# A two-layer transformer on one core: GpSimd's mask products wait for the end of VectorE's step

## The chip, the cores and the metric

The kernel runs on one core of one Trainium2 chip. The time is the device time of the whole program in microseconds (us), read on the chip; the kernel before took 189.35 us as the median of three runs (189.24 to 190.22). A core has TensorE (matrix products, PE in the rows), VectorE (DVE), ScalarE (ACT), GpSimd (POOL) and SyncE (SP, which here only issues transfers). Each runs its own instructions strictly in order and meets the others at semaphores. SBUF is the memory that all engines use; PSUM receives TensorE's results.

## The reference, cut to what matters

The input is 16 rows of 64 tokens of width 128. Six blocks follow one another, in two layers: self-attention with rotary positions, cross-attention, feed-forward; then self-attention, cross-attention and feed-forward of a second kind, with gates on the first and the last. All arithmetic is float32. The change touches the second layer's attention blocks, which compute this (16 heads of width 8):

```
x_norm = modulate(_ln(x), shift_a, scale_a)
qkv = x_norm @ W_qkv + b_qkv
attn_w = softmax(einsum('bhqd,bhkd->bhqk', q, k) * scale)
attn_out = einsum('bhqk,bhkd->bqhd', attn_w, v) @ W_proj + b_proj
x = x + gate_a[:, None] * attn_out
q_c = _ln(x) @ W_qc + b_qc
kv_c = _ln(context) @ W_kvc + b_kvc
c_attn_w = softmax(einsum('bhqd,bhsd->bhqs', q_c, k_c) * scale)
x = x + c_attn_out @ W_cproj + b_cproj
```

Here `_ln` subtracts the mean and divides by the root of variance plus epsilon. In the cross-attention block it is taken of x and of the context, so two norms per step where the others have one.

## The kernel before, in words

The work is cut into 48 items. Item g is one pair of batch rows (128 tokens, one per partition) in one block: 0 to 7 are SELF0, 8 to 15 CROSS0, 16 to 23 FFN0, 24 to 31 SELF1, 32 to 39 CROSS1, 40 to 47 FFN1. The items run in a software pipeline: every engine has its own loop over steps t, and at step t it works on several items at different stages. No scheduler is at work: the order of each engine is the order in which its loop calls the functions, and the steps of the engines are held together by semaphores alone, so one engine may be ahead of another. 

VectorE's step t, in this order: `column_maxima(t - 3)` reduces the scores in PSUM to `mk` (L745); `invert_sums` and `divide` of item t - 5 read PSUM (L768, L777); `join_maxima(t - 3)` makes two small instructions `mx` from `mk` (L755, both inputs in SBUF); `gate_output(t - 6)` makes `gy` where the item has a gate (L811); `add_residual(t - 6)` updates x (L821); `normalise(t + 1)` makes `z` from x (and from the context in CROSS1) with mean and reciprocal deviation (L713); `statistics(t + 2)` ends the step with `stats`, `mv` and `var` (L695, L698, L701), each once or, in CROSS1, twice. The last instruction signals `var_done`. `norms_before(g)` counts the norms of all items ahead of g.

GpSimd's step t: `spread_q(t - 2)` makes the mask products `QM` (L424): the queries of an item, repeated eight times, times a 0/1 mask that keeps one head each, in two instructions of 128 x 512 elements, one per batch row. Before them it waits that the queries are there (`qk_copied`, signalled by ScalarE in the second layer, `qk_summed` by VectorE in the first) and that the QM buffer, one of three, has been read. Then `invert_deviation(t + 1)` turns var into `rstd` with a power of -1/2 (L433, one or two one-column instructions); then `add_bias(t - 2)` adds a bias row to x (L455), in SELF1 and FFN1 after a product of gate and bias (L451).

ScalarE copies queries and keys from PSUM into `qkT` (L541, `add_qk_bias`), takes the exponentials `P` (L579) and modulates the inputs. TensorE makes scores from QM and the keys (L866, `scores`); the maxima `mx` go by a transfer to the row tile `flat` and are subtracted in the scores by one more product (L984); then follow values, output and the next projections.

So item g passes GpSimd's mask products in step g + 2, and in the same step GpSimd makes rstd of item g + 3, which VectorE needs late in its step g + 2. The variance of item g + 3 is the last thing in VectorE's step g + 1.

Of the kernel before, what the change touches and what calls it, by code (L numbers as in the profile page):

```python
# [111 lines left out]
def attention_index(g):  # L112

    block, pair = divmod(g, PAIRS)
    return sum(k in ATTN for k in KINDS[:block]) * PAIRS + (pair if KINDS[block] in ATTN else 0)
# [7 lines left out]
def plain_index(g):  # L123

    block, pair = divmod(g, PAIRS)
    return sum(k in (SELF1, CROSS1) for k in KINDS[:block]) * PAIRS + (pair if KINDS[block] in (SELF1, CROSS1) else 0)


def rope_index(g):
    block, pair = divmod(g, PAIRS)  # L130
    return sum(k in ROPE for k in KINDS[:block]) * PAIRS + (pair if KINDS[block] in ROPE else 0)
# [12 lines left out]
def build(nc, x_d, ctx_d, ctxT_d, condT_d, w_d, lnw_d, wmod_d, vec_d, row_d, const_d, few_d, out_d):  # L144
    with ExitStack() as stack:
# [6 lines left out]
        def sem(name):  # L152
            return stack.enter_context(nc.semaphore(name))
# [84 lines left out]
        var_done = sem("var_done")  # L238
# [39 lines left out]
        def kind(g):  # L278
            return KINDS[g // PAIRS]

        def steps():
            return range(-2, N_ITEMS + LAST_LAG)

        def valid(g):
            return 0 <= g < N_ITEMS

        def attn(g):
            return valid(g) and kind(g) in ATTN
# [4 lines left out]
        def wait(eng, signal, count):  # L293

            if count > 0:
                eng.wait_ge(signal, count)
# [17 lines left out]
        def half_of(head_half, b):  # L314

            return (head_half + b) % 2
# [3 lines left out]
        def gated_before(g):  # L320
            block, pair = divmod(g, PAIRS)
            return sum(k in (SELF1, FFN1) for k in KINDS[:block]) * PAIRS + (pair if KINDS[block] in (SELF1, FFN1) else 0)
# [3 lines left out]
        def biased_before(g):  # L326
            return max(0, g - FFN0 * PAIRS)

        def scaled(g):

            return 2 <= g < FFN0 * PAIRS

        def norms_before(g):

            return g + min(max(g - CROSS1 * PAIRS, 0), PAIRS)
# [61 lines left out]
        @block.gpsimd  # L397
        def _(pool):

            nc.gpsimd.memset(VM[:], 0.0).then_inc(zeroed, 1)  # L400
            nc.gpsimd.memset(minus_half[:], -0.5).then_inc(zeroed, 1)
            pool.wait_ge(zeroed, 2)
            for h2 in range(2):
                for b in range(2):
                    at = 64 * half_of(h2, b)
                    nc.gpsimd.memset(VM[at:at + 64, :, b, :, VC * h2 + HD:VC * h2 + VC], 1.0).then_inc(den_set, 1)
            pool.wait_ge(den_set, 4)

            hp_mask = const[:, C_HP:C_HP + 8].unsqueeze(2).broadcast_to([128, 8, S])

            def spread_q(g):

                a = attention_index(g)
                if a == 0:
                    pool.wait_ge(loaded["const"], 16)

                wait(pool, s_done, a - 2)
                if kind(g) in ROPE:
                    wait(pool, qk_summed, rope_index(g) + 1)
                else:  # L420
                    wait(pool, qk_copied, plain_index(g) + 1)
                for b in range(2):
                    q = qkT[:, a % 3, 0, b, :].unsqueeze(1).broadcast_to([128, 8, S])
                    nc.gpsimd.tensor_tensor(QM[:, a % 3, b], q, hp_mask, ALU.mult).then_inc(qm_ready, 1)  # L424

            def invert_deviation(g):

                before = norms_before(g)
                if g >= 2:
                    wait(pool, z_ready, norms_before(g - 1))  # L430
                for i in range(1 + (kind(g) == CROSS1)):
                    wait(pool, var_done, before + i + 1)
                    nc.gpsimd.tensor_tensor(rstd[:, g % 2, i:i + 1], var[:, g % 2, i:i + 1], minus_half[:],  # L433
                                            ALU.pow).then_inc(rstd_done, 1)
                if scaled(g):
                    pool.wait_ge(rstd_done, before + 1)
                    nc.gpsimd.tensor_scalar(shift[:, g % 2:g % 2 + 1], mv[:, g % 2, 0, 0:1], rstd[:, g % 2, 0:1], -1.0,
                                            ALU.mult, ALU.mult).then_inc(shift_ready, 1)

            def add_bias(g):  # L440

                p, n = g % PAIRS, biased_before(g)
                if n == 0:
                    pool.wait_ge(loaded["bias"], 16)
                wait(pool, z_ready, norms_before(g) + 1)
                bias = bias_rep[:, BIASES[kind(g)]]
                if kind(g) in (SELF1, FFN1):
                    m = gated_before(g)
                    pool.wait_ge(gate_loaded, 32)
                    wait(pool, biased, n)  # L450
                    nc.gpsimd.tensor_tensor(gated_bias[:, m % 2], gate_rep[:, p, 0 if kind(g) == SELF1 else 1], bias,  # L451
                                            ALU.mult).then_inc(bias_gated, 1)
                    pool.wait_ge(bias_gated, m + 1)
                    bias = gated_bias[:, m % 2]
                nc.gpsimd.tensor_tensor(x[:, p], x[:, p], bias, ALU.add).then_inc(biased, 1)  # L455

            def set_context_ones():

                pool.wait_ge(rstd_done, 2)
                pool.wait_ge(ctx_zeroed, 1)  # L460
                for h2 in range(2):
                    for b in range(2):
                        at = 64 * half_of(h2, b)
                        nc.gpsimd.memset(ctx_VM[at:at + 64, :, b, :, VC * h2 + HD:VC * h2 + VC], 1.0).then_inc(ctx_den_set, 1)
                pool.wait_ge(ctx_den_set, 4)

            for t in steps():
                if attn(t - 2):
                    spread_q(t - 2)
                if valid(t + 1):  # L470
                    invert_deviation(t + 1)
                if t == 0:
                    set_context_ones()
                if valid(t - 2) and kind(t - 2) in BIASES:
                    add_bias(t - 2)
# [689 lines left out]
```

## Time and profile before

| what | us |
|---|---|
| median of 3 runs | 189.35 |
| profiled execution, its own time | 189.45 |
| its span in the trace | 187.6 |
| VectorE busy in the span | 153.0 (82%) |
| TensorE busy | 168.4 (90%) |
| GpSimd busy | 122.5 (65%) |
| the 64 mask products | 65.8, mean 1.049 each |

The granted clock of TensorE is at its full level (2.4 GHz) in all 40 slices of the page. A timeline row gives the start in us from the span's start, the length in us, engine and line, operation, the tile written and the tiles read, their sizes and "xN" for N instructions merged in one row; in brackets stands idle time of the engine ahead of it and what released it, where the profile sees one. A length runs from start to completion, and the next instruction may start before it is over. A wait for several semaphores is put down to the one that came last by the profile, which can name an engine that was not the one. The second self-attention block lies at about 97 to 120 us, the second cross-attention block at about 115 to 165 us.

### The profile page before, as it was taken

Reading aid. Unit: us, or ns where it says so; the run is one execution under the profiler, and the core shown is the slowest. Engines: PE = TensorE matmul, PEld = TensorE weight load, DVE = VectorE, ACT = ScalarE, POOL = GpSimd, SP = SyncE. Lnnn points to the kernel's source line nnn. Section 1 sums busy time; section 2 is a strip of 40 time slices with the busy share of each in tenths; the row PEclk is TensorE's granted clock in tenths of the full one; section 3 lists DMA queues with packets and bytes.
Section 4 is the critical chain, followed back from the end, with each engine's and each line's share of the span. In section 5 each row is a group of like instructions: output and inputs, shape, how many; then the busy total and the mean of one; then the engine's idle time right before and its main releaser. Section 6 shows DMA issues by size and latency. Waiting matters only on the chain. (4 is left out here: it accounts for less than half of the span.)

```text
span 187.6 us, 8038 instructions
## 1 busy us (share of the span) xinstructions
PE 168.4 (90%) x3038; PEld 119.0 (63%) x3038; DVE 153.0 (82%) x501; ACT 125.4 (67%) x361; POOL 122.5 (65%) x196
## 2 busy tenths in 40 slices
PE   6999988999989998899999798986799999898994
PEld 2575655666655564679996455654566656577993
DVE  5479989999999999887626979999999998968533
ACT  3746966776566455476888778666667778469861
POOL 4457566668876876324439979997688877834720
PEclk9999999999999999999999999999999999999999
DMA  4996000000000000000900000000000000000101
GB/s 111 372 402 216 5 5 5 7 2 7 5 7 7 5 5 2 9 5 11 211 8 0 5 4 9 5 7 5 2 7 5 2 5 10 5 7 0 31 28 56
DMA packets 8749, 7.51 MB, mean 40 GB/s; under 512 B 2916, under 2 KB 7432, under 8 KB 8712
## 3 DMA queue, kind: packets, MB, share of 16 engines
q1 hardware_dynamic: 8240, 6.90, 12.4%
q8 instruction: 24, 0.39, 0.9%
q10 hardware_dynamic: 472, 0.11, 0.5%
q14 instruction: 13, 0.11, 0.2%
HBM read 6.21 MB, written 0.54 MB: 36 GB/s over the span
## 5 line engine op out<-in xcount | busy, mean ns | idle before, releaser
L424 POOL TENSOR_TENSOR QM<-qkT,const 128x512 f32<-128x512 f32 x64 | 65.8, 1049 | 30.3 <-DVE qkT L737 17.6
L579 ACT ACTIVATE P<-ST_ps 128x1024 f32<-128x1024 f32 x32 | 32.8, 1025 | 39.3 <-PE ST_ps L984 39.3
L433 POOL TENSOR_TENSOR rstd<-var,minus_half 128x1 f32<-128x1 f32 x56 | 30.9, 557 | 22.2 <-DVE var L701 22.2
L745 DVE TRANSPOSE_TENSOR_REDUCE mk<-ST_ps 128x32 f32<-128x1024 f32 x32 | 40.0, 1249 | 1.7 <-PE ST_ps L866 1.1
L866 PE MATMUL QK_ps<-xnT,w 128*128 128x128 f32 x224 | 32.6, 281 | 0.6 <-ACT hT L600 0.5
L984 PE MATMUL ST_ps<-flat,negsel 128*128 128x512 f32 x64 | 23.4, 447 | 7.6 <-DMA flat<-mx 7.2
L866 PEld LDWEIGHTS QK_ps<-xnT,w 128*128 128x128 f32 x224 | 29.0, 196 | 1.5 <-issue 1.2
L866 PE MATMUL ST_ps<-QM,qkT 64*64 64x512 f32 x192 | 26.9, 614 | 1.1 <-ACT P L579 1.0
L866 PEld LDWEIGHTS O_ps<-VM,P 128*32 128x32 f32 x1536 | 15.4, 110 | 18.4 <-issue 18.3
L522 ACT ACTIVATE xnT<-T_ps,mod_shift,mod_scale 128x64 f32<-128x64 f32 x72 | 25.3, 408 | 1.2 <-PE T_ps L901 0.6
L713 DVE TENSOR_SCALAR z<-x,mv,rstd 128x128 f32<-128x128 f32 x34 | 13.1, 385 | 7.3 <-POOL rstd L433 6.4
L866 PE MATMUL O_ps<-VM,P 128*32 128x18 f32 x1536 | 17.7, 187 | 0.3 <-ACT oT L588 0.3
L984 PEld LDWEIGHTS ST_ps<-flat,negsel 128*128 128x128 f32 x64 | 9.5, 188 | 11.0 <-DMA flat<-mx 10.6
L755 DVE TENSOR_TENSOR mx<-mk 32x32 fp32r<-32x32 f32 x64 | 14.5, 226 | 2.0
L557 ACT ACTIVATE VM<-QK_ps 64x64 f32<-64x64 f32 x64 | 14.3, 223 | 0.6
L901 PE MATMUL T_ps<-const,z 128*128 128x128 f32 x56 | 14.6, 283 | 0.0
L695 DVE BATCH_NORM_STATS2 stats<-x 128x6 f32<-128x128 f32 x48 | 13.6, 284 | 0.8 <-DMA x<-in_x 0.8
L866 PE MATMUL VY_ps<-w,oT 128*128 128x128 f32 x64 | 12.4, 275 | 0.0
L1013 PE MATMUL O_ps<-const,o 128*128 128x128 f32 x32 | 9.5, 298 | 3.0 <-DVE o L777 3.0
L901 PEld LDWEIGHTS T_ps<-const,z 128*128 128x128 f32 x56 | 7.9, 141 | 6.1 <-DVE z L713 1.8
L600 ACT ACTIVATE hT<-QK_ps,vec 128x128 f32<-128x128 f32 x32 | 9.2, 369 | 2.8 <-PE QK_ps L866 2.8
L866 PEld LDWEIGHTS VY_ps<-w,oT 128*128 128x128 f32 x64 | 9.7, 192 | 1.8
(87 smaller groups left out, 292.5 us busy)
## 6 DMA issues: line engine op xcount, KB each, us to landing
w<-in_w SPq DMA_DIRECT2D x2, 512.0 KB, 7.7
gate_rep<-gate_rows SPq DMA_DIRECT2D x2, 512.0 KB, 6.1
ctxT<-in_ctxT SPq DMA_DIRECT2D x1, 512.0 KB, 6.4
w<-in_w SPq DMA_DIRECT2D x2, 256.0 KB, 7.4
ctx<-in_ctx SPq DMA_DIRECT2D x1, 512.0 KB, 10.1
flat<-mx SPq DMA_DIRECT2D x32, 8.0 KB
out_x<-x SPq DMA_DIRECT2D x8, 64.0 KB, 1.5
w<-in_w SPq DMA_DIRECT2D x1, 448.0 KB, 5.7
```

Source lines behind the costliest of these rows:

```text
L424: nc.gpsimd.tensor_tensor(QM[:, a % 3, b], q, hp_mask, ALU.mult).then_inc(qm_ready, 1)
L433: nc.gpsimd.tensor_tensor(rstd[:, g % 2, i:i + 1], var[:, g % 2, i:i + 1], minus_half[:], ALU.pow).then_inc(rstd_done, 1)
L522: i = nc.scalar.activation(xnT[:, g % 3, 0, b], T_ps[:, S * b:S * b + S], ACT.Identity, scale=mod_scale[:, k, 2 * p + b:2 * p + b + 1], bi ...
L557: i = nc.scalar.activation(VM[at:at + 64, m % 4, b, :, VC * h2:VC * h2 + HD], value_tile(g)[64 * b:64 * b + 64, 64 * h2:64 * h2 + 64].rear ...
L579: nc.scalar.activation(P[:, a % 2].rearrange("p b h s -> p (b h s)"), ST_ps[:, 1024 * (a % 2):1024 * (a % 2) + 1024], ACT.Exp, scale=SCALE ...
L695: nc.vector.bn_stats(stats[:, g % 2, i], src[:, p]).then_inc(stats_done, 1)
L713: nc.vector.tensor_scalar(z[:, g % 2, i], src[:, p], mv[:, g % 2, i, 0:1], rstd[:, g % 2, i:i + 1], ALU.subtract, ALU.mult).then_inc(z_rea ...
L745: nc.vector.tensor_reduce(mk[:, a % 2], ST_ps[:, 1024 * (a % 2):1024 * (a % 2) + 1024].rearrange("p (j q) -> p q j", q=32), AX.X, ALU.max, ...
L755: nc.vector.tensor_tensor(mx[32 * c:32 * c + 32, a % 2], mk[64 * c:64 * c + 32, a % 2], mk[64 * c + 32:64 * c + 64, a % 2], ALU.max).then_ ...
L866: return nc.tensor.matmul(out, lhsT, rhs, start=first, stop=last)
L901: mm = nc.tensor.transpose(T_ps[:, 128 * i:128 * i + 128], z[:, g % 2, i], ident)
L984: i = nc.tensor.matmul(ST_ps[:, at:at + 512], negsel[:, b], flat[:, a % 2], start=False, stop=True, skip_group_check=True)
```

## The change

In the branch for items of SELF1 and CROSS1 one wait is added ahead of the two mask products:

```diff
                 else:
                     wait(pool, qk_copied, plain_index(g) + 1)
+                    wait(pool, var_done, norms_before(g + 4))
                 for b in range(2):
```

`norms_before(g + 4)` counts all norms up to and with item g + 3. It is the same count that `invert_deviation(g + 3)`, behind the products on GpSimd, waits for with its last norm. Nothing else is changed: the same instructions stand in the same order on all engines, and lines below 421 have a number greater by one.

On GpSimd in the CROSS1 block, from the products of one item to its bias (QM mask products, rstd reciprocal deviations of the item three ahead, x the residual stream), before:

```order
L424 TENSOR_TENSOR QM<-qkT,const 128x512 [waits qk_copied,s_done]
L424 TENSOR_TENSOR QM<-qkT,const 128x512
L433 TENSOR_TENSOR rstd<-var,minus_half 128x1 [waits var_done,z_ready]
L433 TENSOR_TENSOR rstd<-var,minus_half 128x1 [waits var_done]
L455 TENSOR_TENSOR x<-x,bias_rep 128x128 [waits z_ready]
```

and the same place now:

```order
L425 TENSOR_TENSOR QM<-qkT,const 128x512 [waits var_done,qk_copied,s_done]
L425 TENSOR_TENSOR QM<-qkT,const 128x512
L434 TENSOR_TENSOR rstd<-var,minus_half 128x1 [waits var_done,z_ready]
L434 TENSOR_TENSOR rstd<-var,minus_half 128x1 [waits var_done]
L456 TENSOR_TENSOR x<-x,bias_rep 128x128 [waits z_ready]
```

The first product has the condition var_done beside its two others; no row has moved.

In the SELF1 block, on GpSimd, with the gated bias, before:

```order
L424 TENSOR_TENSOR QM<-qkT,const 128x512 [waits qk_copied,s_done]
L424 TENSOR_TENSOR QM<-qkT,const 128x512
L433 TENSOR_TENSOR rstd<-var,minus_half 128x1 [waits var_done,z_ready]
L451 TENSOR_TENSOR gated_bias<-gate_rep,bias_rep 128x128 [waits biased,gate_loaded,z_ready]
L455 TENSOR_TENSOR x<-x,gated_bias 128x128 [waits bias_gated]
```

and now:

```order
L425 TENSOR_TENSOR QM<-qkT,const 128x512 [waits var_done,qk_copied,s_done]
L425 TENSOR_TENSOR QM<-qkT,const 128x512
L434 TENSOR_TENSOR rstd<-var,minus_half 128x1 [waits var_done,z_ready]
L452 TENSOR_TENSOR gated_bias<-gate_rep,bias_rep 128x128 [waits biased,gate_loaded,z_ready]
L456 TENSOR_TENSOR x<-x,gated_bias 128x128 [waits bias_gated]
```

Here too only the condition on the first product is new.

## Rows read from the trace of the kernel before

**Rows 1.** Stretches: us, busy us (instructions) by engine, cross-attention steps, TensorE clock, DMA.
```profile
core 0: us, PE busy (x) PEld busy (x) DVE busy (x) ACT busy (x) POOL busy (x), PEclk, DMA share, GB/s
131.66:148.01 16.35, 14.28 (x339) 9.51 (x337) 15.48 (x61) 11.71 (x36) 13.21 (x20) 1.00 0.03 5
```

**Rows 2.** Timeline, VectorE: start, us, line, operation, [idle before]; one cross-attention step.
```profile
135.74 1.25 DVE L745 TRANSPOSE_TENSOR_REDUCE mk<-ST_ps 128x32 f32<-128x1024 f32 x1
...
137.49 0.40 DVE L755 TENSOR_TENSOR mx<-mk 32x32 fp32r<-32x32 f32 x2
137.92 0.29 DVE L811 TENSOR_TENSOR gy<-VY_ps,gate_rep 128x128 f32<-128x128 f32 x1
138.30 0.29 DVE L821 TENSOR_TENSOR x<-x,gy 128x128 f32<-128x128 f32 x1
138.51 0.34 DVE L713 TENSOR_SCALAR z<-x,mv,rstd 128x128 f32<-128x128 f32 x1
138.77 0.34 DVE L713 TENSOR_SCALAR z<-ctx,mv,rstd 128x128 f32<-128x128 f32 x1
...
139.63 0.27 DVE L701 TENSOR_SCALAR var<-mv 128x1 f32<-128x1 f32 x2
139.83 1.25 DVE L745 TRANSPOSE_TENSOR_REDUCE mk<-ST_ps 128x32 f32<-128x1024 f32 x1
```

**Rows 3.** Timeline, GpSimd, the same step.
```profile
134.82 2.10 POOL L424 TENSOR_TENSOR QM<-qkT,const 128x512 f32<-128x512 f32 x2 [1.52 <-PE ST_ps L866]
136.89 1.06 POOL L433 TENSOR_TENSOR rstd<-var,minus_half 128x1 f32<-128x1 f32 x2
137.92 0.45 POOL L455 TENSOR_TENSOR x<-x,bias_rep 128x128 f32<-128x128 f32 x1
138.91 2.10 POOL L424 TENSOR_TENSOR QM<-qkT,const 128x512 f32<-128x512 f32 x2 [0.54 <-PE ST_ps L866]
```

**Rows 4.** Timeline, ScalarE: keys and queries of item 34.
```profile
138.15 0.62 ACT L541 ACTIVATE qkT<-QK_ps,vec 128x128 f32<-128x128 f32 x2
```

**Rows 5.** Timeline of GpSimd, then VectorE: one-norm steps near the end.
```profile
155.20 2.05 POOL L424 TENSOR_TENSOR QM<-qkT,const 128x512 f32<-128x512 f32 x2 [1.03 <-PE ST_ps L866]
157.20 0.55 POOL L433 TENSOR_TENSOR rstd<-var,minus_half 128x1 f32<-128x1 f32 x1
...
162.86 0.55 POOL L433 TENSOR_TENSOR rstd<-var,minus_half 128x1 f32<-128x1 f32 x1 [0.84 <-DVE var L701]
...
157.86 0.40 DVE L713 TENSOR_SCALAR z<-x,mv,rstd 128x128 f32<-128x128 f32 x1
...
158.71 0.15 DVE L701 TENSOR_SCALAR var<-mv 128x1 f32<-128x1 f32 x1
...
162.56 0.15 DVE L701 TENSOR_SCALAR var<-mv 128x1 f32<-128x1 f32 x1
```

**Rows 6.** Timeline of GpSimd, then VectorE: where the two overlap.
```profile
104.48 2.04 POOL L424 TENSOR_TENSOR QM<-qkT,const 128x512 f32<-128x512 f32 x2
...
124.71 2.05 POOL L424 TENSOR_TENSOR QM<-qkT,const 128x512 f32<-128x512 f32 x2
...
105.89 0.89 DVE L755 TENSOR_TENSOR mx<-mk 32x32 fp32r<-32x32 f32 x2
...
124.75 1.08 DVE L713 TENSOR_SCALAR z<-ctx,mv,rstd 128x128 f32<-128x128 f32 x1
...
129.87 1.06 DVE L713 TENSOR_SCALAR z<-ctx,mv,rstd 128x128 f32<-128x128 f32 x1
```

**Rows 7.** Timeline of GpSimd, then VectorE: the second self-attention block.
```profile
101.02 2.04 POOL L424 TENSOR_TENSOR QM<-qkT,const 128x512 f32<-128x512 f32 x2
...
112.75 2.05 POOL L424 TENSOR_TENSOR QM<-qkT,const 128x512 f32<-128x512 f32 x2 [0.60 <-ACT qkT L541]
...
101.06 0.15 DVE L701 TENSOR_SCALAR var<-mv 128x1 f32<-128x1 f32 x1
...
116.87 0.27 DVE L701 TENSOR_SCALAR var<-mv 128x1 f32<-128x1 f32 x2
```

**Rows 8.** Timeline, TensorE: scores of item 34.
```profile
141.86 1.09 PE L866 MATMUL ST_ps<-QM,qkT 64*64 64x512 f32 x8
```

## The prediction

> **Names.** Item g is one pair of batch rows in one block; g = 24 to 31 is SELF1, 32 to 39 CROSS1, 40 to 47 FFN1. v(k) is the end of the last variance of item k (L701), Q(g) the start of the first of the two mask products of item g (L424), mk, mx, x, z the tiles of VectorE's step, M the start of mk. The change makes Q(g) wait for v(g+3), which ends VectorE's step ahead.
>
> **What bounds the kernel now.** I read the stretch view of the cross-attention steps first: in 131.66 to 148.01 us, four steps, VectorE is busy 15.48 of 16.35 us, TensorE 14.28, GpSimd 13.21 [rows 1]. Then VectorE's own timeline: one step runs from mk at 135.74 to mk at 139.83, 4.09 us, and no row in it shows idle time [rows 2]. So VectorE's instruction stream sets the step, and GpSimd beside it has room. GpSimd's rows show how: QM(33) starts at 134.82 and QM(34) at 138.91, both with idle time ahead of them [rows 3]. The page names TensorE as the releaser, but qkT(34) by ScalarE ends at 138.15 + 0.62 = 138.77, 0.14 ahead of QM(34) [rows 4]; that is the wait that ends last. The order on GpSimd matters: QM(g), then the reciprocal deviations rstd(g+3) (one, or two where item g+3 is in CROSS1), then the bias. VectorE's z(g+3) needs rstd(g+3), and the next variance follows z. Today the products are already over when VectorE gets to z: QM(33) ends at 134.82 + 2.10 = 136.92, both rstd at 137.95, and the first z starts at 138.51 [rows 2, 3].
>
> **What the change adds.** No arithmetic, no transfer, no moved instruction: one more condition on 16 pairs of products. Queued behind the waiting products are rstd, bias, and the next item's products. VectorE waits for rstd, TensorE's scores wait for QM.
>
> *Where it bites.* v(37) is the variance at 139.63 + 0.27 = 139.90; QM(34) would start 0.15 behind it, at 140.05, against 138.91: 1.14 later [rows 2, 3]. The 0.15 is the gap from the variance that ends at 162.56 + 0.15 = 162.71 to the rstd that waited for it, 162.86 [rows 5]. For a few items (24, 27, 28, 38, 39) qkT comes later than v(g+3), and the wait is free at first; QM(28), at 112.75, is one released by ScalarE [rows 7].
>
> *The loop that it closes.* Once Q(g) waits for v(g+3), the path v(k), QM(k-3), rstd(k), z(k), statistics, v(k+1) is a ring with no slack from another step. Its pieces:
> - v(k) to Q: 0.15 [rows 5].
> - Q to the first rstd: 2.00, from 155.20 to 157.20 [rows 5]. The pair in rows 3 takes 2.07 there (134.82 to 136.89); I take 2.00, since the later place lies under mk, which reads PSUM, rather than under z, and the pairs at 104.48 and 112.75 also took 2.04 and 2.05 in all [rows 6, 7].
> - a second rstd, where item k is in CROSS1: 1.06 - 0.55 = 0.51 [rows 3, 5].
> - rstd's start to z's start: 0.66, from 157.20 to 157.86 [rows 5].
> - z to the end of the next variance: 158.86 - 157.86 = 1.00 for one norm [rows 5]. With two norms, 138.77 to 139.90 is 1.13, and 0.06 or 0.07 more for a z that had to wait (0.40 us long against 0.34) [rows 2, 5]: 1.20. From two norms to one: 1.00.
>
> Steps with two norms in both: 0.15 + 2.00 + 0.51 + 0.66 + 1.20 = **4.52 us**, against 4.09. From two to one (v39 to v40): 4.32. One and one: **3.81 us**.
>
> *Does VectorE's own stream take longer still?* M lies 0.07 ahead of v (139.83, 139.90), so Q is M + 0.22 and the second product runs until M + 2.26, over the mx pair that starts at M + 1.75 (137.49) [rows 2]. The trace shows what this does: mx at 105.89 takes 0.89 for two instead of 0.40 and ends at 106.78, 2.30 behind the products' start at 104.48, that is 0.26 behind their end [rows 6]. So mx ends at M + 2.52 instead of M + 2.15, and the stream becomes 4.09 + 0.37 = 4.46. The ring's 4.52 is longer by a hair and sets the step.
>
> *The start of the stretch.* Q(25) was 101.02; v(28) ends at 101.06 + 0.15 = 101.21, so it becomes 101.36, +0.34 [rows 7]. mx there ends 2.30 behind Q, so the maxima, their transfer, the exponentials and the qkT behind them go 0.34 later. QM(27) and QM(28), which ScalarE releases, pass on the same 0.34 and no more. v(32) was 116.87 + 0.27 = 117.14 and becomes 117.48 [rows 7].
>
> *The sum.* From v(32): seven steps of 4.52 (to v39), one of 4.32, three of 3.81 (to v43) are 31.64 + 4.32 + 11.43 = 47.39. Before, v(32) to v(43) took 162.71 - 117.14 = 45.57 [rows 5, 7]. This includes two steps that the change shortens: z at 124.75 and at 129.87 took 1.08 and 1.06 instead of 0.34, caught by the first product of a pair (QM(31) at 124.71) [rows 6]; later products no longer meet z. So the stretch grows by 1.82, with the start 2.16. The last mk comes right behind v(43), every later maxima, weighing and FFN product queues behind it on TensorE in order, and nothing shows slack that takes the lag back: I carry all of it.
>
> *What hides the rest.* Scores(34) start at 141.86, M + 2.03 [rows 8]. The first half of QM is ready at M + 1.3, the second at M + 2.26, while the scores' second half begins at 2.03 + 0.55 (half of 1.09). TensorE waits for nothing new. If that cover of 0.3 us were gone, the delay would still have to eat the rest of VectorE's step before mk is late.
>
> **A rule against a row.** The mx pair at 137.49 runs while the second rstd is in flight (137.40 to 137.95), and takes its plain 0.40 [rows 2, 3]; so a one-element rstd holds up no two-input instruction of VectorE, while a 512-element product does (rows 6). The Trainium skill, SBUF — State Buffer, section "SBUF: two separate sides", says that VectorE (in a two-port mode or with two SBUF inputs) and GpSimd lock a shared port pair, that the first to start has it for the whole instruction, and that the other is fully blocked. The trace agrees for products against mx and z, not for rstd against mx. By the page's rule, read to the letter, the residual x would be held by rstd too, and the outcome would be the second rival below.
>
> **Rivals.**
> 1. *Forecast: the ring at 4.52.* The profiled execution took 189.45 (span 187.6 and 1.85 around it), 0.10 over the median 189.35. 189.45 + 2.16 = 191.61, on the median's scale 191.5. Ends: each of the 11 passes could be 0.05 shorter, and the 0.34 at the start not carried: 0.9 less, 190.6. With 2.07 for the pair as in rows 3: 11 x 0.07 = 0.8 more, 192.3.
> 2. *The first z is caught too.* With gate and residual as in rows 2 (mx end, +0.03 gy, +0.38 x, +0.21 z), the first z starts at Q + 2.92, and the bias, 1.03 behind rstd (136.89, 137.92 [rows 3]), at Q + 3.04 with two rstd. A z that starts 0.14 ahead of GpSimd's instruction is free (138.77 against 138.91 [rows 2, 3]); one 0.04 behind it waits for its end (124.75, ending 0.08 behind the first of the pair [rows 6]). The margin of 0.12 is thin. If it fails, the first z ends at the bias's end + 0.08, Q + 3.57, the second follows at 3.49, and the statistics start at Q + 3.75 instead of 3.50: +0.25 in the four steps g = 32 to 35. In g = 29 to 31 a second bias instruction follows and catches the second z: +0.53 in three. Together 4 x 0.25 + 3 x 0.53 = 2.6: 194.1. It decides if x slips by 0.1 us.
> 3. *Faster: only the two stalls go.* The long z cost 0.74 + 0.72 = 1.46 [rows 6]; without a longer step the time would be 187.9. This needs a ring no longer than the old step, thus products and rstd that fit in 4.09: the pair would have to take 1.57 instead of 2.00. Every pair in the rows takes 2.04 to 2.10, so against.
> 4. *Nothing happens:* v(g+3) is there before qkT(g) in all the steps, or a later wait swallows the lag: 189.35. Against: rows 2 to 4 put it 1.13 behind.
>
> **Chances.** Forecast 0.62; rival 2 and what lies between 0.20; rival 3 0.06; rival 4 0.05; a lag partly taken back between 190.3 and 190.6, or over 194.1, 0.07. The likeliest is 191.5. The range of 8 in 10 takes the forecast's ends and rival 2: 190.6 to 194.1. Half a per cent, 0.95 us, is what a measurement of this kernel tells from no change. Faster 0.06, same 0.06, slower 0.88.
>
> **What the profile after would show.** QM rows of g = 29 to 37 that start 0.15 behind var, with VectorE as the releaser; mk to mk at 4.5 us in the cross-attention steps; mx pairs of 0.7 to 0.8 us there; z after a wait for rstd, 0.40 long; no z of 1 us. A first z of over 0.5 us means rival 2. A step of 4.1 us, or z with no wait, would break the ring. I would be wrong above all if the 2.00 of the pair or the 0.15 of the wait were other in the new place: each 0.1 us is 1.1 us in the total.

## The result: 194.55 us against 189.3, slower by 2.7%

| | before | changed |
|---|---|---|
| median, us | 189.3 (189.04 to 190.22, 4 runs) | 194.55 (194.28 to 195.0, 4 runs) |
| ratio | | 1.0272, interval 1.0253 to 1.0291 |
| profiled execution: span, own time | 187.6, 189.45 | 192.5, 194.28 |

The direction was right, the size was not: 191.5 was forecast, with a range to 194.1. The time lies just above the range, by the second of the rivals.

The page of the changed kernel, for the two groups of VectorE that grew (busy us, mean ns of one instruction, idle ahead of them), and for GpSimd's products; then the two groups as they were before:

```profile
L425 POOL TENSOR_TENSOR QM<-qkT,const 128x512 f32<-128x512 f32 x64 | 65.4, 1044 | 35.7 <-DVE qkT L738 17.8
...
L714 DVE TENSOR_SCALAR z<-x,mv,rstd 128x128 f32<-128x128 f32 x34 | 14.8, 436 | 7.4 <-POOL rstd L434 6.4
L756 DVE TENSOR_TENSOR mx<-mk 32x32 fp32r<-32x32 f32 x64 | 18.7, 292 | 2.0
```

```profile
L713 DVE TENSOR_SCALAR z<-x,mv,rstd 128x128 f32<-128x128 f32 x34 | 13.1, 385 | 7.3 <-POOL rstd L433 6.4
...
L755 DVE TENSOR_TENSOR mx<-mk 32x32 fp32r<-32x32 f32 x64 | 14.5, 226 | 2.0
```

The products take what they took (65.8 us in all before, 65.4 now), though GpSimd idles longer ahead of them (30.3 us before, 35.7 now). One `mx` instruction went from a mean of 226 ns to 292, one z from 385 to 436. VectorE's busy time grew from 153.0 to 158.6 us with the same instructions, so it does no more work: it is held inside its instructions.

Four cross-attention steps by the stretch view, the answer to [rows 1]:

```profile
core 0: us, PE busy (x) PEld busy (x) DVE busy (x) ACT busy (x) POOL busy (x), PEclk, DMA share, GB/s
132.57:151.77 19.20, 16.40 (x341) 10.55 (x339) 18.33 (x62) 11.83 (x36) 13.97 (x20) 1.00 0.02 4
```

19.20 us for what took 16.35: 4.80 us a step in place of 4.09. TensorE's granted clock is at its full level in both. VectorE's timeline of one such step, the answer to [rows 2]:

```profile
137.37 1.25 DVE L746 TRANSPOSE_TENSOR_REDUCE mk<-ST_ps 128x32 f32<-128x1024 f32 x1
...
139.12 0.80 DVE L756 TENSOR_TENSOR mx<-mk 32x32 fp32r<-32x32 f32 x2
139.95 0.29 DVE L812 TENSOR_TENSOR gy<-VY_ps,gate_rep 128x128 f32<-128x128 f32 x1
140.33 0.29 DVE L822 TENSOR_TENSOR x<-x,gy 128x128 f32<-128x128 f32 x1
140.54 0.65 DVE L714 TENSOR_SCALAR z<-x,mv,rstd 128x128 f32<-128x128 f32 x1
141.11 0.34 DVE L714 TENSOR_SCALAR z<-ctx,mv,rstd 128x128 f32<-128x128 f32 x1
...
141.98 0.27 DVE L702 TENSOR_SCALAR var<-mv 128x1 f32<-128x1 f32 x2
142.17 1.25 DVE L746 TRANSPOSE_TENSOR_REDUCE mk<-ST_ps 128x32 f32<-128x1024 f32 x1
```

and GpSimd's, the answer to [rows 3]:

```profile
137.61 2.04 POOL L425 TENSOR_TENSOR QM<-qkT,const 128x512 f32<-128x512 f32 x2 [1.31 <-DVE var L702]
139.62 1.07 POOL L434 TENSOR_TENSOR rstd<-var,minus_half 128x1 f32<-128x1 f32 x2
140.65 0.46 POOL L456 TENSOR_TENSOR x<-x,bias_rep 128x128 f32<-128x128 f32 x1
142.42 2.05 POOL L425 TENSOR_TENSOR QM<-qkT,const 128x512 f32<-128x512 f32 x2 [1.31 <-DVE var L702]
```

Read the two together. The variance ends at 141.98 + 0.27 = 142.25, and the products of the next item start 0.17 behind it, with VectorE named as the releaser. The `mx` pair at 139.12 takes 0.80 and ends at 139.92, 2.31 behind the products' start at 137.61: it waits for the second product. Then comes what the forecast took as free: the first z starts at 140.54 and takes 0.65. The bias started at 140.65, 0.11 *behind* it, and ends at 141.11; z ends at 141.19. The z was held although it started first by the profile.

In SELF1, where two bias instructions stand behind rstd, the second z, which starts 0.08 ahead of the second one, is held too; the step is 5.08 us (mk from 122.42 to 127.50):

```profile
122.42 1.25 DVE L746 TRANSPOSE_TENSOR_REDUCE mk<-ST_ps 128x32 f32<-128x1024 f32 x1
...
125.58 0.65 DVE L714 TENSOR_SCALAR z<-x,mv,rstd 128x128 f32<-128x128 f32 x1
126.15 0.61 DVE L714 TENSOR_SCALAR z<-ctx,mv,rstd 128x128 f32<-128x128 f32 x1
...
127.50 1.25 DVE L746 TRANSPOSE_TENSOR_REDUCE mk<-ST_ps 128x32 f32<-128x1024 f32 x1
```

```profile
125.69 0.46 POOL L452 TENSOR_TENSOR gated_bias<-gate_rep,bias_rep 128x128 f32<-128x128 f32 x1
126.23 0.46 POOL L456 TENSOR_TENSOR x<-x,gated_bias 128x128 f32<-128x128 f32 x1
```

The last mk moved from 162.64 to 167.62 us, and the span's end from 187.6 to 192.5: 4.98 and 4.9, so all of the lag reached the end.

### The profile page after: what moved, and what is told of

Read it like the earlier page. It is cut to its first block and busy times, and to the rows that moved or that the text cites. A ratio compares the mean times of both kernels' runs of the same rounds, so it can differ in the third digit from the quotient of the medians.

```text
span 192.5 us, 8038 instructions
## 1 busy us (share of the span) xinstructions
PE 171.8 (89%) x3038; PEld 120.9 (63%) x3038; DVE 158.6 (82%) x501; ACT 125.5 (65%) x361; POOL 122.3 (64%) x196
## 5 line engine op out<-in xcount | busy, mean ns | idle before, releaser
L425 POOL TENSOR_TENSOR QM<-qkT,const 128x512 f32<-128x512 f32 x64 | 65.4, 1044 | 35.7 <-DVE qkT L738 17.8
L867 PE MATMUL ST_ps<-QM,qkT 64*64 64x512 f32 x192 | 29.7, 614 | 1.2 <-ACT P L580 1.0
L714 DVE TENSOR_SCALAR z<-x,mv,rstd 128x128 f32<-128x128 f32 x34 | 14.8, 436 | 7.4 <-POOL rstd L434 6.4
L756 DVE TENSOR_TENSOR mx<-mk 32x32 fp32r<-32x32 f32 x64 | 18.7, 292 | 2.0
L867 PEld LDWEIGHTS ST_ps<-QM,qkT 64*64 64x64 f32 x192 | 7.0, 131 | 6.6 <-ACT P L580 2.5
```

Source lines behind the costliest of these rows:

```text
L714: nc.vector.tensor_scalar(z[:, g % 2, i], src[:, p], mv[:, g % 2, i, 0:1], rstd[:, g % 2, i:i + 1], ALU.subtract, ALU.mult).then_inc(z_rea ...
L756: nc.vector.tensor_tensor(mx[32 * c:32 * c + 32, a % 2], mk[64 * c:64 * c + 32, a % 2], mk[64 * c + 32:64 * c + 64, a % 2], ALU.max).then_ ...
L867: return nc.tensor.matmul(out, lhsT, rhs, start=first, stop=last)
```

## The experiments

Each is one edit of the kernel before or of the changed one. "The wait" is the added `wait(pool, var_done, norms_before(g + 4))`. Medians and ratios are against the kernel before on the same chip.

### Which block pays

```diff
-                    wait(pool, var_done, norms_before(g + 4))
+                    if kind(g) == SELF1:
+                        wait(pool, var_done, norms_before(g + 4))
```

> The wait stands only in the SELF1 block (items 24 to 31). Theory (the ring variance, products, rstd, z, variance sets the step; its price is the step's growth, part of it a z held by the bias): the changed kernel's variances were late by 0.9 us at the end of that block (126.63 to 127.57), so about +0.9 us, 190.2. Rival (the lateness of the products themselves is what costs, through TensorE's scores): these eight products wait about as long in sum as the other eight, so about half of the 5.2 us, near 192.

Measured: 190.32 us, ratio 1.0042 (1.0025 to 1.0059), thus +0.9 us. With CROSS1 in place of SELF1 in this edit:

> The wait stands only in the CROSS1 block (items 32 to 39). Theory of the ring: from the variance of item 34 on the changed kernel needs 40.12 us to that of item 43, the kernel before 36.08, so +4.0 us, 193.3. Rival (lateness at the scores): about half of the 5.2 us, near 192.

Measured: 192.77 us, ratio 1.0152 (1.0127 to 1.0178), +3.3 us. The split is uneven, as the steps' lengths say and as an even cost for each late product does not. But I had set the border wrongly: the step from the variance of item 34 to that of item 35 is gated by the products of item 31, the last of SELF1. In the cross-only kernel that step took 126.78 to 131.16, 4.38 us, where the changed kernel has 5.07; this is 0.7 of the difference between 4.0 and 3.3. The two parts sum to 4.2 us, not 5.2; this step is 0.7 of what is missing. In the profiled executions the last mk stands 1.09 us later than before for the self-attention part and 3.59 for the cross-attention part, 4.68 together against 4.98 for the changed kernel, so there less is missing than in the medians.

### A wait that is always over

```diff
-                    wait(pool, var_done, norms_before(g + 4))
+                    wait(pool, var_done, norms_before(g + 3))
```

> A control: the same extra wait on var_done, but for the variance of item g+2 in place of g+3, a step older and always there. All theories that need lateness: 189.3, no change within 0.3%. If a third condition on the product costs by itself (16 waits), the time rises by more than 0.5 us.

Measured: 189.46 us against 189.5, ratio 1.0016 (0.9991 to 1.004). The condition as such costs nothing that this measurement can tell; 16 more waits are not the cause.

### The wait moved 0.8 us earlier

```diff
-                    wait(pool, var_done, norms_before(g + 4))
+                    wait(pool, z_ready, norms_before(g + 3))
```

> The products wait for the last z of item g+2 (z_ready) in place of the variance of item g+3, which comes about 0.8 us later. The ring then runs z, products, rstd, z: 0.15 + 2.00 + 0.51 + 0.66 + 0.4 = 3.7 us with two norms, under VectorE's 4.09. Ring theory: no slower step, and the products can no longer catch a z of 1 us: 188 to 189.5. If any tie of the products to VectorE's step costs, most of the 5 us remain: over 192.

Measured: 189.42 us, ratio 0.9986 (0.9966 to 1.0007). The products are tied to VectorE's step as before, only earlier in it, and the 5 us are gone. But the steady step is 4.32 us, not 4.09 (mk at 134.81 and 139.13). One step's x and the bias:

```profile
141.74 0.47 DVE L822 TENSOR_TENSOR x<-x,gy 128x128 f32<-128x128 f32 x1
```

```profile
140.58 1.06 POOL L434 TENSOR_TENSOR rstd<-var,minus_half 128x1 f32<-128x1 f32 x2
141.61 0.46 POOL L456 TENSOR_TENSOR x<-x,bias_rep 128x128 f32<-128x128 f32 x1
```

The residual x takes 0.47 in place of 0.29: the bias at 141.61 ends at 142.07, and x, which reads two tiles in SBUF, at 142.21. That is 0.18 of the 0.23; the `mx` pair, at 0.44, has 0.04 more. What the two steps without a caught z gained (mk at 130.49 in place of 131.66), the steady steps gave back.

### The bias out of z's way

This is the run for the miss. The changed kernel, and in `add_bias`:

```diff
+                if kind(g) in (SELF1, CROSS1):
+                    wait(pool, z_ready, norms_before(g + 4))
                 bias = bias_rep[:, BIASES[kind(g)]]
```

> The changed kernel, and GpSimd's bias instructions of SELF1 and CROSS1 also wait until VectorE's z of item g+3 are done, so that none can meet them. If the bias behind the second rstd holds the first z (and in SELF1 the gated sum the second), the step with two norms falls from 4.80 and 5.08 to the ring's bare 4.5 us: 2.0 to 2.6 us less than the changed kernel, 192.0 to 192.6. If it is the rstd in flight that holds z, or the ring's length is otherwise 4.8, nothing changes: 194.5 or a little over.

Measured: 192.88 us, ratio 1.0159 (1.0133 to 1.0184): 1.7 us less than the changed kernel, short of the 2.0 to 2.6 expected. VectorE's step:

```profile
136.36 1.25 DVE L748 TRANSPOSE_TENSOR_REDUCE mk<-ST_ps 128x32 f32<-128x1024 f32 x1
...
138.11 0.80 DVE L758 TENSOR_TENSOR mx<-mk 32x32 fp32r<-32x32 f32 x2
...
139.53 0.34 DVE L716 TENSOR_SCALAR z<-x,mv,rstd 128x128 f32<-128x128 f32 x1
139.79 0.34 DVE L716 TENSOR_SCALAR z<-ctx,mv,rstd 128x128 f32<-128x128 f32 x1
...
140.85 1.25 DVE L748 TRANSPOSE_TENSOR_REDUCE mk<-ST_ps 128x32 f32<-128x1024 f32 x1
```

```profile
138.61 1.06 POOL L434 TENSOR_TENSOR rstd<-var,minus_half 128x1 f32<-128x1 f32 x2
140.28 0.45 POOL L458 TENSOR_TENSOR x<-x,bias_rep 128x128 f32<-128x128 f32 x1 [0.60 <-DVE z L716]
141.10 2.04 POOL L425 TENSOR_TENSOR QM<-qkT,const 128x512 f32<-128x512 f32 x2 [0.37 <-DVE var L704]
```

Both z take 0.34, and the step is 4.49 us, where the forecast had 4.52 for the ring and 4.46 for VectorE's stream. So the bias is what held z. Whether the rstd in flight could hold a z as well, these rows do not tell: the pair ends at 139.67, and a z let go 0.08 behind that would be over by its plain end, 139.87, all the same. A row of the changed kernel tells it: the z at 154.67, with the rstd pair in flight from 154.01 to 155.07, takes 0.35; let go 0.08 behind the pair it would have taken 0.49.

The two z say one thing more. In the one-norm steps of the changed kernel z waits for rstd: it starts 0.33 behind x (158.70 and 159.03) and takes 0.40. Here the first z starts 0.21 behind x (139.32), the second 0.26 behind the first, and both take 0.34, as in the kernel before: none waited, so the step is not shown to be set by the path through rstd. VectorE's own stream, with `mx` held by the late products, leads to the second z at 139.79; the second rstd, at 139.13, with its 0.66 leads to 139.79 too. Both paths begin at the late products, and in this trace they cannot be told apart by length.

The `mx` pair still takes 0.80. What is short of the expected gain is lost around SELF1, where two bias instructions behind z push the next products back: `mx` takes 0.9 to 1.2 in the two-norm steps there, which are 4.60 to 4.89 us long.

### Where is the edge?

The changed kernel, and the bias waits for the residual x, just ahead of the first z:

```diff
+                if kind(g) in (SELF1, CROSS1):
+                    wait(pool, x_ready, g - 3)
                 bias = bias_rep[:, BIASES[kind(g)]]
```

> The changed kernel, and the bias also waits for the residual x of item g-4, which ends about 0.1 us before the first z starts. The bias then starts 0.23 us behind the first z in place of 0.11. If 0.23 is enough for z to be free, the first z takes 0.34 in place of 0.65 and only the second is held: steps of 4.67 in place of 4.80 and 5.08, about 1.7 us less than the changed kernel, 192.8. If z is still caught at 0.23, the statistics start later still and the time is 194.5 to 195.5.

Measured: 193.07 us, ratio 1.0191 (1.0168 to 1.0215), 1.5 us less than the changed kernel. In the steady step the first z has 0.23 us of lead on the bias and is free (0.34), the second starts 0.03 behind it and is held (0.51); mk runs from 136.45 to 141.11, 4.66 us against the 4.67 expected:

```profile
139.62 0.34 DVE L716 TENSOR_SCALAR z<-x,mv,rstd 128x128 f32<-128x128 f32 x1
139.88 0.51 DVE L716 TENSOR_SCALAR z<-ctx,mv,rstd 128x128 f32<-128x128 f32 x1
```

```profile
139.85 0.46 POOL L458 TENSOR_TENSOR x<-x,bias_rep 128x128 f32<-128x128 f32 x1
```

The same run holds two z with a lead of 0.10 and 0.11, with opposite ends. VectorE, then GpSimd:

```profile
112.59 0.63 DVE L716 TENSOR_SCALAR z<-x,mv,rstd 128x128 f32<-128x128 f32 x1
...
157.70 0.35 DVE L716 TENSOR_SCALAR z<-x,mv,rstd 128x128 f32<-128x128 f32 x1
```

```profile
112.69 0.46 POOL L454 TENSOR_TENSOR gated_bias<-gate_rep,bias_rep 128x128 f32<-128x128 f32 x1 [0.20 <-issue]
...
157.81 0.55 POOL L458 TENSOR_TENSOR x<-x,bias_rep 128x128 f32<-128x128 f32 x1 [0.21 <-DVE x L824]
```

At 112.59 z loses and takes 0.63; at 157.70 it wins, takes 0.35, and the bias pays instead, 0.55 in place of 0.46. So a lead of 0.10 to 0.11 us by these rows is on the edge; in both cases GpSimd had been idle for 0.2 us ahead of it, so that is not what decides. What does was not found.

### rstd ahead of the products

The kernel before, with the two calls in GpSimd's step exchanged for SELF1 and CROSS1:

```diff
+                rstd_first = attn(t - 2) and kind(t - 2) in (SELF1, CROSS1)
-                if attn(t - 2):
+                if attn(t - 2) and not rstd_first:
                     spread_q(t - 2)
                 if valid(t + 1):
                     invert_deviation(t + 1)
+                if rstd_first:
+                    spread_q(t - 2)
```

> The kernel before, with rstd(g+3) ahead of the products of item g in SELF1 and CROSS1. Products start behind the variance, as in the changed kernel, even 0.5 to 1.1 us later, but rstd and z no longer wait for them: the ring is open. If the ring alone were the cause, the step would be VectorE's 4.1 us and the time 189 to 190. If what the products overlap counts too, they now run from about M + 1.3 to M + 3.3, over mx, x and z: mx and z are held for about 1 us, the step is 5 to 5.5 us and the time 196 to 201.

Measured: 198.67 us, ratio 1.0497 (1.0468 to 1.0526), inside the second expectation. rstd no longer waits for a product, and the kernel is slower than the changed one. The step is 5.15 us (138.67 to 143.82):

```profile
138.67 1.25 DVE L748 TRANSPOSE_TENSOR_REDUCE mk<-ST_ps 128x32 f32<-128x1024 f32 x1
...
140.43 1.45 DVE L758 TENSOR_TENSOR mx<-mk 32x32 fp32r<-32x32 f32 x2
...
142.29 0.29 DVE L824 TENSOR_TENSOR x<-x,gy 128x128 f32<-128x128 f32 x1
142.50 0.34 DVE L716 TENSOR_SCALAR z<-x,mv,rstd 128x128 f32<-128x128 f32 x1
```

```profile
138.76 1.07 POOL L433 TENSOR_TENSOR rstd<-var,minus_half 128x1 f32<-128x1 f32 x2 [1.66 <-DVE var L704]
139.79 2.04 POOL L424 TENSOR_TENSOR QM<-qkT,const 128x512 f32<-128x512 f32 x2
141.79 0.46 POOL L455 TENSOR_TENSOR x<-x,bias_rep 128x128 f32<-128x128 f32 x1
```

The excess over the kernel before, 1.06 us a step, is in one place: the `mx` pair takes 1.45 us in place of 0.40, until the products from 139.79 to 141.83 are over; x and z come after them and take their plain 0.29 and 0.34. I had also expected z to be held; it was not. So late products cost without the path from the products to rstd: the variance releases rstd and the products, the products hold `mx`, and `mx` holds back x, z and the next variance. This is a loop as well, closed by the hold of `mx` in place of rstd.

### Other starts for the products, and fewer bias instructions

First the wait for the last z for the products of items 30, 31 and 32 alone, on the kernel before:

```diff
+                    if g in (30, 31, 32):
+                        wait(pool, z_ready, norms_before(g + 3))
```

> The kernel before; the products of items 30, 31 and 32 alone wait for the last z of item g+2, so that they can't catch a z (1.08 and 1.06 us in the kernel before). The other steps keep their 4.09 us. The run in which all products waited for z had mk at 130.49 in place of 131.66: about -1.1 us, 188.2. If the products of item 33 on fall into another place in VectorE's step once the stalls are gone, the gain is lost again: 189.4.

Measured: 189.35 us against 189.5, ratio 0.9996 (0.9981 to 1.0011): nothing. The caught z was only passed on to the first product without the wait:

```profile
133.67 1.06 DVE L715 TENSOR_SCALAR z<-ctx,mv,rstd 128x128 f32<-128x128 f32 x1
```

```profile
133.57 2.08 POOL L426 TENSOR_TENSOR QM<-qkT,const 128x512 f32<-128x512 f32 x2 [0.23 <-PE ST_ps L868]
```

That led to a wait that can stand in all steps without moving the bias onto x: the first z instead of the last.

```diff
-                    wait(pool, var_done, norms_before(g + 4))
+                    wait(pool, z_ready, norms_before(g + 3) - 1)
```

> The products wait for the first z of item g+2, one z earlier than in the run that waited for the last. In the steady step of the kernel before this changes little (products start 0.08 us later, M - 0.84), the bias stays clear of the residual x, and no product can come ahead of the second z. If the placement of GpSimd's instructions in VectorE's step is what counts, the steps of 5.06 and 5.11 us shrink to about 4.5 and those of 4.09 stay: about -1.1 us, 188.3. If the step becomes 4.3 as with the wait for the last z: 189.4.

Measured: **187.87 us** against 189.43, ratio 0.9912 (0.9889 to 0.9935). It beats both kernels. VectorE, then GpSimd, around the step of 125.48 to 129.76:

```profile
128.04 0.29 DVE L822 TENSOR_TENSOR x<-x,gy 128x128 f32<-128x128 f32 x1
128.25 0.52 DVE L714 TENSOR_SCALAR z<-x,mv,rstd 128x128 f32<-128x128 f32 x1
128.70 0.33 DVE L714 TENSOR_SCALAR z<-ctx,mv,rstd 128x128 f32<-128x128 f32 x1
...
129.76 1.25 DVE L746 TRANSPOSE_TENSOR_REDUCE mk<-ST_ps 128x32 f32<-128x1024 f32 x1
133.85 1.25 DVE L746 TRANSPOSE_TENSOR_REDUCE mk<-ST_ps 128x32 f32<-128x1024 f32 x1
```

```profile
128.24 0.46 POOL L456 TENSOR_TENSOR x<-x,gated_bias 128x128 f32<-128x128 f32 x1
128.95 2.05 POOL L425 TENSOR_TENSOR QM<-qkT,const 128x512 f32<-128x512 f32 x2 [0.25 <-DVE z L714]
```

The products start 0.25 behind the second z, which is free. The steps that took 5.06 and 5.11 us take 4.28, the steady ones 4.09 as before (129.76 to 133.85). The first z of a gated step still takes 0.52, held by the bias at 128.24.

Then the gated bias products, taken out of the steps: one instruction of 128 x 1024 ahead of the block, on the kernel before.

```diff
+            def gate_biases():
+                pool.wait_ge(gate_loaded, 32)
+                nc.gpsimd.tensor_tensor(attn_bias[:], gate_rep[:, :, 0],
+                                        bias_rep[:, BIASES[SELF1]].unsqueeze(1).broadcast_to([128, PAIRS, D]),
+                                        ALU.mult).then_inc(bias_gated, 1)
...
+                if t - 2 == SELF1 * PAIRS:
+                    gate_biases()
```

> The kernel before, with the eight products of gate and bias of SELF1 made by one instruction ahead of the block, while GpSimd waits for the first queries, instead of one in each step. GpSimd then has 3.6 us of work in a step in place of 4.1, its products no longer drift into z, and only one bias instruction is left to meet x or z. Placement theory: the steps between 117 and 131.7 us (4.43, 5.06, 5.11) fall towards 4.1 to 4.4, 1.5 to 2.3 us less: 187.1 to 187.9. If the drift comes from the other engines: no change, 189.4.

`attn_bias` is a new tile for the eight products; in `add_bias` the items of SELF1 read it and leave their own product out.

Measured: 187.33 us, ratio 0.9899 (0.9862 to 0.9936). The profiled execution was longer than the others (189.26 us), so only step lengths are read from it. The mk rows stand at 118.65, 123.06, 127.43 and 131.53 us: steps of 4.41, 4.37 and 4.10 in place of 4.43, 5.06 and 5.11. And both edits together:

> Both of the two together. If the first alone removes all catches, the wait adds nothing: the time of the version without it, within 0.3 us. If a product still meets a z there, another 0.7 us less.

Measured: **186.86 us**, ratio 0.987 (0.9846 to 0.9894). This is 0.5 us below the gate product alone, between the two cases expected, but the intervals of the last three overlap, so that the two together beat either alone is not shown; that each beats the kernel before is.

## Why the prediction was wrong, and where it was right

- **What bounds the kernel: right for the kernel before.** After the change VectorE is as full (18.33 of 19.20 us in the four steps), but in part with instructions that are held: a loop over both engines sets the step. TensorE does not: `mk` waited for it 0.4 us in all of the stretch from 96 to 168 us.
- **The wait bites at once, 0.15 behind the variance: right**, 0.17 in the rows of after.
- **The start, +0.34: right.** The variance of item 32 ended at 117.14 + 0.27 = 117.41, against 117.14, in a trace that is 0.06 earlier at the head of the block (z at 100.15 against 100.21): +0.33. The way there was not quite the forecast's: the products of item 27 were released by the variance, at 108.99, and not by ScalarE.
- **One-norm steps at 3.81: right.** mk from 156.12 to 159.95 is 3.83, and z at 159.03 waits for rstd and takes 0.40, as the ring has it.
- **The ring as what sets the two-norm step: not borne out.** The forecast wanted a z of 0.40 behind a wait for rstd there. None is found in the steady steps: with the bias in the way the first z takes 0.65 and the second 0.34, without it both take 0.34, and the step of 4.49 is reached as well through the held `mx`, which the forecast had at 4.46.
- **mx held, ending 2.30 behind the start of the products: right**, 0.80 us and 2.31.
- **Two-norm steps at 4.52: wrong, and this is the miss.** They take 4.80, with the gated bias 5.08. The step of the prediction that failed is the choice between rival 1 and rival 2: a first z with 0.12 us of lead on the bias was taken as free. Its place was right (z at Q + 2.93, bias at Q + 3.04, forecast 2.92 and 3.04). The row that it leaned on had a lead of 0.14, and that does not carry down to 0.11: the first z, started 0.11 ahead, took 0.65 until the bias was over. With the hold the working gave 4.77 and 5.05, and 194.1 in all; measured were 4.80, 5.08 and 194.55. The bias out of the way gave 4.49. With the margin that thin a chance of 0.2 was too low, and a range that ended at the bare sum of rival 2 left no room for the 0.03 us more in each of seven steps. In the trace v(32) to v(43), the variances of items 32 to 43, took 50.28 us against 49.98 for that rival, 0.3 of the 0.45 by which the time lies over the range's end. The rest is not in the trace: the profiled execution took 194.28 us, 0.27 less than the median.
- **Two stalls of z go: right.** No z of the changed kernel takes 1 us. That gain was inside the sum.
- **TensorE's cover: right.** In the changed kernel TensorE's waits are for the maxima's transfer, o and P; none is for QM.
- **The whole lag reaches the end: right**, 4.98 us at the last mk and 4.9 in the span.

The rule of the Trainium skill that was weighed (SBUF — State Buffer, "SBUF: two separate sides") is that VectorE and GpSimd share a port pair, locked for the whole instruction by whichever starts first. That one of the two is held until the other is over is what the traces show for products and bias against mx, x and z: z ends 0.08 behind the bias, and a bias that lost took 0.09 longer. Who is held does not follow the starts by the profile: the first z of seven two-norm steps of the changed kernel started 0.11 ahead of GpSimd's instruction, and it is the one held. For rstd, a one-column instruction, the rule does not hold in these rows: the z at 154.67 started 0.14 behind the second rstd and took 0.35. Read to the letter it led to rival 2 by way of x held under rstd; x took its plain 0.29 at 140.33, so the outcome was that rival's, but by the bias alone.

## What to carry to other kernels

A wait that lines one engine up with another closes a ring, and the ring's length is to be added up from the rows, by every path that closes it: here late products stood ahead of rstd and the bias, and they held `mx`, which stands ahead of the next variance too. Where GpSimd and VectorE read SBUF at the same time, look at the place of an instruction within the other engine's step and not at its length alone: the same products cost nothing under the reduction from PSUM (`mk` takes 1.25 us in every row shown), 0.4 to 1.05 us over two small SBUF instructions, and a wait chosen 1 us earlier gained 0.9% where this one lost 2.7%. When a forecast hangs on a lead of a tenth of a microsecond, both outcomes belong in the range with like weight.

## What was not expected of the hardware

- An instruction of VectorE that starts first by the profile can still be held by one of GpSimd: with leads of 0.10 and 0.11 us both outcomes were seen, with 0.14 and more none was held. In the trace of before one z with a lead of 0.11 on a product (129.61 and 129.72) was free, and the product took 1.13 us in place of 1.04.
- The price is lopsided: a z that starts 0.10 or 0.11 us ahead of the bias and loses takes 0.63 to 0.66 us in place of 0.34, a bias that loses to z takes 0.55 in place of 0.46.
- A one-column rstd (0.55 us) held neither mx nor x nor z: x at 140.33 in the changed kernel started about 0.2 us into the second rstd and took its plain 0.29. A bias of 128 columns (0.46 us) holds x and z.
